# Two transformer layers on one core: updates merged into the blocks ahead of them, other shares of zero rows, 159 expert tiles

### Which function is being tuned?

```python
x = x + _layernorm(_L0_attn_ref(_layernorm(x), ...))   # delta rule, 16 heads
x = x + _layernorm(_L0_ffn_ref(_layernorm(x), ...))    # 64 experts, top 6, and a shared one
x = x + _layernorm(_L1_attn_ref(_layernorm(x), ...))   # causal attention with rotary
x = x + _layernorm(_L1_ffn_ref(_layernorm(x), ...))    # gated, 2 of 4 kept
...
scores = jax.nn.softmax(x @ w_router.T, axis=-1)
topw, topi = jax.lax.top_k(scores, K)
combine = jnp.zeros((T, E), x.dtype).at[jnp.arange(T)[:, None], topi].add(topw)
def body(acc, ws):
    g, v, o, cw = ws
    return (acc + cw[:, None] * _swiglu(x, g, v, o), None)
routed, _ = jax.lax.scan(body, jnp.zeros_like(x), (wg, wv, wo, combine.T))
shared = _swiglu(x, swg, swv, swo)
return (routed + shared).reshape(b, s, h)
```

### What was edited?

The update behind the delta rule's output, and the last one behind the feed-forward, are no phases of their own any more: their instructions are appended to the block of the phase in front, behind a wait for the statistics (VectorE) and for y (ScalarE). The loads of the router's and the shared expert's weights move from the first update to the head of the routing's SyncE stream. SyncE writes 55 zero rows and ScalarE 9. The expert pipelines have 159 steps instead of 160, so the rest behind their loops changes too: with an unrolling of 16, TensorE's last 19 steps stand behind its loop instead of 4.

```diff
-XT = 160
+XT = 159
...
 def phase_update(nc, st, y, tag, ahead):
 
     with ExitStack() as ctx:
...
+        tools = opener(nc, ctx, tag)
         block = ctx.enter_context(nc.Block())
...
+        update(nc, st, block, tools, y, ahead)
+
+
+def update(nc, st, block, tools, y, ahead, agg_before=None, y_before=None):
...
+    @block.scalar
+    def _(act):
+        if y_before is not None:
+            act.wait_ge(*y_before)
+        finish_stats(nc, st, act, None, eps, root, rstd)
+        normalise(st, act, y, shift, shifted, yn)
...
+    @block.vector
+    def _(dve):
+        if agg_before is not None:
+            dve.wait_ge(*agg_before)
+        finish_stats(nc, st, None, dve, eps, root, rstd)
+        find_shift(st, dve, shift, shifted)
...
-def phase_delta_out(nc, st, ot, wo, onw, y):
+def phase_delta_out(nc, st, ot, wo, onw, y, ahead):
...
         sb, ps, sem = opener(nc, ctx, "do")
+        updating = opener(nc, ctx, "up1")
...
+        update(nc, st, block, updating, y, ahead, (agg, NT), (y_ok, NT))
...
-    LATE = NE - 12
+    LATE = NE - 9
...
     @block.sync
     def _(sp):
+        wr.load(sp)
+        ws.load(sp)
         sp.wait_ge(pad_ok, 1)
 
         zero_rows(sp, range(LATE))
...
-def phase_ffn(nc, st, wgu, wd, y):
+def phase_ffn(nc, st, wgu, wd, y, out):
...
         sb, ps, sem = opener(nc, ctx, "ff")
+        ending = opener(nc, ctx, "la")
...
+        last(nc, st, block, ending, y, out, (agg, NT), (y_ok, NT + 1))
+
+
+def last(nc, st, block, tools, y, out, agg_before, y_before):
...
+    @block.scalar
+    def _(act):
+        act.wait_ge(*y_before)
+        finish_stats(nc, st, act, None, eps, root, rstd)
+        normalise(st, act, y, shift, shifted, yn)
...
+    @block.vector
+    def _(dve):
+        dve.wait_ge(*agg_before)
+        finish_stats(nc, st, None, dve, eps, root, rstd)
+        find_shift(st, dve, shift, shifted)
...
-                phase_delta_out(nc, st, ot, wo, gain, y)
+                phase_delta_out(nc, st, ot, wo, gain, y, ())
...
-            phase_update(nc, st, y, "up1", (wr, ws))
...
-        phase_ffn(nc, st, wgu, wd, y)
-        phase_last(nc, st, y, out)
+        phase_ffn(nc, st, wgu, wd, y, out)
```

More of the change, by code:

```diff
@@ L230, in phase_update @@
     with ExitStack() as ctx:
[L231 to L235, removed]
-        block = ctx.enter_context(nc.Block())
[L238 to L273, removed]
@@ new lines, in phase_update, with _ @@
+        tools = opener(nc, ctx, tag)
+        block = ctx.enter_context(nc.Block())
+        update(nc, st, block, tools, y, ahead)
+def update(nc, st, block, tools, y, ahead, agg_before=None, y_before=None):
+    sb, ps, sem = tools
+    eps, root, rstd = sem("eps"), sem("root"), sem("rstd")
+    shifted, yn, x_pool, x_dve, stat, agg = (sem(n) for n in ("shifted", "yn", "x_pool", "x_dve", "stat", "agg"))
+    stats = sb("stats", [P, NT, 6])
+    shift = sb("shift", [P, NT])
+    @block.sync
+    def _(sp):
+        for w in ahead:
+            w.load(sp)
+    @block.scalar
[4 more added lines that the diff above has]
+        normalise(st, act, y, shift, shifted, yn)
+    @block.gpsimd
+    def _(pool):
+        for t in range(0, NT, 2):
+            pool.wait_ge(yn, t + 1)
+            pool.tensor_tensor(st.x[:, t, :], st.x[:, t, :], y[:, t, :], ALU.add).then_inc(x_pool, 1)
+    @block.vector
[4 more added lines that the diff above has]
+        find_shift(st, dve, shift, shifted)
+        for t in range(NT):
+            if t % 2:
+                dve.wait_ge(yn, t + 1)
+                dve.tensor_tensor(st.x[:, t, :], st.x[:, t, :], y[:, t, :], ALU.add).then_inc(x_dve, 1)
+            else:
+                dve.wait_ge(x_pool, t // 2 + 1)
+            if t > 0:
+                if (t - 1) % 2:
+                    dve.wait_ge(x_dve, t // 2)
+                dve.bn_stats(stats[:, t - 1, :], st.x[:, t - 1, :]).then_inc(stat, 1)
+        dve.wait_ge(x_dve, NT // 2)
+        dve.bn_stats(stats[:, NT - 1, :], st.x[:, NT - 1, :]).then_inc(stat, 1)
+        for t in range(NT):
+            dve.wait_ge(stat, t + 1)
+            dve.bn_aggr(st.mv[:, t, :], stats[:, t, :]).then_inc(agg, 1)
+        dve.wait_ge(agg, NT)
@@ L2157, in _ @@
             pipeline(pe, NT, 2, (1, x_part), (4, h_part), (2, gu_part), (4, y_part))
[L2160 to L2195, removed]
@@ new lines, in phase_ffn, with _ @@
+        last(nc, st, block, ending, y, out, (agg, NT), (y_ok, NT + 1))
+def last(nc, st, block, tools, y, out, agg_before, y_before):
+    sb, ps, sem = tools
+    eps, root, rstd, shifted, yn, x_pool, x_dve, o_d = (
+        sem(n) for n in ("eps", "root", "rstd", "shifted", "yn", "x_pool", "x_dve", "out"))
+    shift = sb("shift", [P, NT])
+    @block.scalar
[3 more added lines that the diff above has]
+        normalise(st, act, y, shift, shifted, yn)
+    @block.gpsimd
+    def _(pool):
+        for t in range(0, NT, 2):
+            pool.wait_ge(yn, t + 1)
+            pool.tensor_tensor(st.x[:, t, :], st.x[:, t, :], y[:, t, :], ALU.add).then_inc(x_pool, 1)
+    @block.vector
[3 more added lines that the diff above has]
+        find_shift(st, dve, shift, shifted)
+        for t in range(1, NT, 2):
+            dve.wait_ge(yn, t + 1)
+            dve.tensor_tensor(st.x[:, t, :], st.x[:, t, :], y[:, t, :], ALU.add).then_inc(x_dve, 1)
+    @block.sync
+    def _(sp):
+        for b in range(B):
+            sp.wait_ge(x_pool, TB // 2 * (b + 1))
+            sp.wait_ge(x_dve, TB // 2 * (b + 1))
+            sp.dma_start(out[b].rearrange("(t p) d -> p t d", p=P),
+                         st.x[:, b * TB:(b + 1) * TB, :]).then_inc(o_d, 16)
+        sp.wait_ge(o_d, 16 * B)
```

### What does the profiler show before the change?

How to read it: one execution, slowest core, us unless ns; L and a number is a source line. 1 busy time by engine, 2 the same in 40 slices (tenths; PEclk the granted TensorE clock), 3 DMA queues, 4 the chain that set the end, 5 groups by cost and what they waited for, 6 DMA issues and landing times. The chain is left out here.

```text
span 1577.4 us, 51352 instructions
## 1 busy us (share of the span) xinstructions
PE 1255.3 (80%) x17285; PEld 910.1 (58%) x17286; DVE 836.7 (53%) x3034; ACT 567.0 (36%) x1483; POOL 616.9 (39%) x684
## 2 busy tenths in 40 slices
PE   4868357885438389999999992397999998499994
PEld 2557357875423167777777772275776665166653
DVE  3356847435891044455544444643666663565654
ACT  3513124334311033333333330342454544433333
POOL 0110123631377536666666662352111122234343
PEclk9955559988559689999999996697999999799997
DMA  2029900000137879999998667000000000200001
GB/s 85 0 99 62 173 4 1 7 0 18 43 125 246 283 209 234 232 236 236 236 234 172 108 102 187 27 1 1 2 2 2 2 2 2 80 1 0 0 0 54
DMA packets 120956, 138.20 MB, mean 88 GB/s; under 512 B 43680, under 2 KB 105504, under 8 KB 120608
## 3 DMA queue, kind: packets, MB, share of 16 engines
q1 hardware_dynamic: 57744, 75.52, 17.8%
q0 software_dynamic: 27648, 34.21, 12.9%
q10 hardware_dynamic: 35472, 27.28, 6.7%
HBM read 140.61 MB, written 56.12 MB: 125 GB/s over the span
## 5 line engine op out<-in xcount | busy, mean ns | idle before, releaser
L1381 POOL DMA_INDIRECT sum_dram<-ro_xt_all,ex_idx x160 | 249.1, 1557 | 173.8 <-DVE ro_xt_all L1509 112.7
L1446 PE MATMUL ro_p_l<-ex_w,ro_xt 128*128 x640 | 217.9, 464 | 0.6 <-ACT ro_xt L1478 0.6
L1504 DVE TENSOR_TENSOR ex_h<-ex_sg,ro_p_l 128x176 f32<-128x176 f32 x160 | 54.1, 338 | 189.5 <-ACT ex_sg L1483 189.5
L1446 PEld LDWEIGHTS ro_p_l<-ex_w,ro_xt 128*128 128x128 f32 x640 | 110.2, 193 | 35.3 <-issue 2.0
L1844 ACT ACTIVATE at_pt<-at_p_r 128x1024 f32<-128x1024 f32 (+3 forms) x128 | 89.9, 703 | 100.6 <-PE at_p_r L1921 94.3
L1797 POOL TENSOR_SCALAR_AFFINE_SELECT at_pt<-at_pt 128x512 f32<-128x512 f32 x64 | 40.6, 634 | 216.4 <-ACT at_pt L1844 216.4
L1208 POOL DMA_INDIRECT xs_dram<-ro_rows,ro_posu x96 | 93.4, 973 | 48.8 <-issue 27.4
L1921 PE MATMUL at_p_r<-at_q,ad_kt 32*128 32x128 f32 x1280 | 108.7, 298 | 0.2 <-ACT at_pt L1844 0.2
L1488 ACT ACTIVATE ex_ht<-ro_p_r 128x256 f32<-128x256 f32 x160 | 61.3, 383 | 122.5 <-PE ro_p_r L1423 122.4
L1809 DVE TENSOR_REDUCE at_off<-at_p_r 128x2 f32<-128x768 f32 (+2 forms) x96 | 66.2, 689 | 71.4 <-PE at_p_r L1890 70.8
L1921 PEld LDWEIGHTS at_p_r<-at_q,ad_kt 32*128 32x128 f32 x1280 | 84.5, 193 | 22.4 <-issue 15.0
(11 more groups left out here) (271 smaller groups left out, 2755.5 us busy)
## 6 DMA issues: line engine op xcount, KB each, us to landing
ex_w<-in_w_x SPq DMA_DIRECT2D x160, 608.0 KB
ro_rows<-xs_dram ACTq DMA_DIRECT2D x160, 134.5 KB, 4.2
xs_dram<-zeros SPq DMA_DIRECT2D x53, 134.5 KB, 2.5
sum_dram<-zeros SPq DMA_DIRECT2D x8, 538.0 KB, 10.6
kvb_dram<-kvb SPq DMA_DIRECT2D x4, 1024.0 KB, 4.1
ex_w<-sum_dram SPq DMA_DIRECT2D x8, 512.0 KB, 8.9
mkv<-kvb_dram SPq DMA_DIRECT2D x48, 64.0 KB, 6.5
sum_dram<-ro_xt_all,ex_idx POOLq DMA_INDIRECT x160
```

The costliest lines, as they stand in the source:

```text
L1381: pool.indirect_dma_start(sum_dram[k % NS], bass.IndirectOffsetOnAxis(idx[k % YB][:, 0:1], 0), y[k % YB][:, :], None, compute_op=ALU.add). ...
L1446: last = pe.matmul(p_gv[k % 2][:, 0:2 * FE], xt[:, k % 2, c, :], w_[:, ds(w, 1), c * 2 * FE:(c + 1) * 2 * FE].rearrange("p o f -> p (o f)" ...
```

### What were the times without the change?

| | |
|---|---|
| median of three runs | 1576.45 us (1574.11 to 1577.71) |
| the profiled execution | 1579.19 us, span 1577.4 us |
| PE busy | 1255.3 us (80%) |
| DVE busy | 836.7 us (53%) |
| POOL busy | 616.9 us (39%) |
| ACT busy | 567.0 us (36%) |
| mean granted TensorE clock | 0.867 |

### Faster or slower?

The kernel needs nearly the same time, 0.34% less.

The changed kernel takes 1572.39 us (median of 11 runs), the kernel before 1577.71 us (11 runs): a ratio of 0.9966 with a 95% interval of 0.9956 to 0.9977, so 3.6 to 6.9 us less. The prediction's 7.7 us lie above that; its 1568.8 us was set against a first median of 1576.45.

The account below looks back on a forecast made before the run. The prediction took four places on the path that sets the end as the bound. Savings of 3.8 (zero rows), 2.3 (tile), 1.6 (last update) and nothing (first update) sum to 7.7 us: 1568.8 us, range 1565.0 to 1574.0.

Parts of the forecast that it names:

- the tile: Expert pipelines: one tile fewer, at 2.49 us a step and 1.86 between the last scatters, was to save 2.3 us.
- the first update: First update: 0.79 us barrier wait goes, two successive releases add 0.3, later router weights add 0.5; together nothing.
- the zero rows: Before the experts: ScalarE writing nine zero rows, not twelve, was to end its wait and start the tiles 3.8 us earlier.
- the last update: After the last aggregation: table load fits under the statistics, root 1.8 us earlier, second semaphore release gives back about 0.2.
- The longer code behind TensorE's loop: Strongest opposing case: fifteen more unrolled steps at 0.7 us instruction fetch return 10.5 us, giving 1579 us; slower 0.05.

### Why was the prediction right about the direction and too large?

The prediction was 7.7 us less, 1568.8 us, with a range of 1565.0 to 1574.0 us. Measured were 1572.39 us beside 1577.71 us, 5.3 us less (3.6 to 6.9), and 4.5 us less in a second measurement (1572.33 beside 1576.86). Direction and range held. Of its four terms the tile (2.3 us) and the first update (nothing) held, the zero rows (3.8 us) and the last update (1.6 us) were too large.

**The main cause.** One tile fewer and the experts' earlier start make the kernel faster, and the merges do not. The tile is the surer part: from the first to the last of GpSimd's scatters of results it is 393.04 us in each of four traces with 160 tiles and 390.55 us in four of five with 159 (391.15 in the fifth), a step of 2.49 us. The earlier start, by the new split of zero rows, brings the experts' first gate product (VectorE's product of the first tile's gate with its values) 1.05 us forward in one pair of traces and 3.1 us in another, counted from GpSimd's last scatter of rows (22.14 to 21.09 us, 23.80 to 20.67 us), and the first scatter of results 0.6 and 1.9 us. Together that is 3.1 and 4.4 us, beside 5.3 and 4.5 us measured in the two cases. What is left of the 5.3 us is smaller than the spread of stages that the change doesn't touch (the stretch from the second update to the last aggregation alone took 565.9 to 569.0 us). Each part alone, against a kernel before of 1581.03 us in a third measurement, had a ratio of 0.9997 (the tile), 0.9985 (the zero rows) and 1.0006 (the merges), each interval about 0.1% to 0.17% either way. The product of the three is 0.9988, 1.9 us less; the changed kernel with one wait of its last update moved took 3.6 us less there, of which that move is worth 1.33 us. The shares are read from the traces: the times agree with them, but don't prove them.

**The zero rows were to give 3.8 us; this step failed in size.** It said that ScalarE's wait ends about 5 us behind its last zero row, so that three rows fewer, 1.26 us each, bring the wait's end forward by all of it. It named the right wait: in all nine traces ScalarE's first load of rows comes 0.73 to 0.76 us after the last zero row has landed, and the scattered rows have landed before. ScalarE did stop 4.7 us earlier, 3.7 of them its own. But the landing, the time from the issue of a transfer until all of it is written, is no constant: the last zero row took 7.4 us from issue to landing instead of 5.6, and 6.7 instead of 5.3 in the second pair of traces. The rows are not fewer: the same transfers only come from another queue, and they run on DMA engines that are already full (a busy share of 1.00 or more from 530 to 550 us in the kernel before), beside the weights of 608 KB an expert. That the weights hold them up is shown: with SyncE's loads of weights held until the zero rows had landed, the last zero row landed in 4.2 us, the first gate product came 16.4 us behind the last scatter instead of 20.7 to 21.1, and the kernel took 1569.57 us beside 1572.33 us. And without weights the DMA engines still were 0.89 busy from 541 to 545 us, at 205 GB/s. The Trainium skill says this in DMA: Bandwidth & Descriptors, Issuing engines are not separate DMA queues: transfers begun by several engines run on the same 16 DMA engines, and starting them on more engines saves only the time it takes to issue them. The traces agree: counted from the last scatter ScalarE was done issuing 4.0 and 3.6 us earlier in the two pairs, and 2.2 us of that reached the load of rows (13.2 to 11.0 us in both). In the third measurement 0.2 us reached the first gate product (26.3 us in both traces with the new split, 26.7 and 26.2 in those with the old).

**The tile was to give 2.3 us**, from a step of 2.49 us in the steady pipeline and 1.86 us between the last scatters. It gave a full step, 2.49 us, as the last spacings are 2.27, 1.86, 1.86 and 1.86 us with either count of tiles. Only in the kernel with this change alone the trace has 1.9 us. The longer code behind TensorE's loop, which was to be the way to a slower kernel, cost nothing that shows: 393.04 us less one step of 2.49 us is the 390.55 us that the changed kernel takes.

**The last update was to give 1.8 us at its root and 0.2 back; it gave 0.54 and took 0.52.** The step said that in one block the table load fits under the statistics. The barrier did go: the root starts 2.75 us after the aggregation's start instead of 3.29. But the table load of 1.28 us stayed in the chain. The merge put a second wait, for y, ahead of the root, and the table load waited for VectorE's step of the root: it started at 1558.09, just behind that step's end at 1558.01, while ScalarE had been free since 1556.15. With the wait for y moved behind the root, which leaves one wait ahead of it, the load started 0.02 us behind the last copy of y, and the root 1.42 us after the aggregation's start. That is 1.33 us less for one line moved. The Trainium skill, in ScalarE: Activation LUTs, What ACT_TABLE_LOAD costs, gives about 1283 ns for the load and about 1380 ns more for a drain, 2.66 us in all. The traces agree on the load (1.28 us) and differ on the drain: the root starts 1.30 us after the load's start. The second release of semaphores and its barrier took 0.52 us where 0.2 were put down.

**The first update was to come out at nothing**, and did: 0.75 us less for the barrier, 0.47 more for the second release, 0.33 more because TensorE waits for the router's weights. They are now asked for 1.8 us ahead of its first transpose, which in all five traces with this change starts 0.04 to 0.05 us after they have landed.

Open is why the zero rows land so differently: the last one took 9.6 to 14.2 us from issue to landing in the third measurement, which ran on a chip of its own, and 5.3 to 7.4 us in the first two, with either split and the weights not held. Open is also why the landing grew with the new split, as the weights flowed beside the zero rows in both kernels. Splitting the zero rows further was not tried.

### What carries over to other kernels?

Moving transfers to another engine's queue saves issue time only; where the DMA engines are full, ask which transfers the wait needs, and hold back the ones that nobody needs yet: holding the weights here gained 2.8 to 4.3 us, the new split 0.2 to 3.1 us at the first gate product. When a phase is merged into the one in front, the barrier goes, but its release of semaphores comes again somewhere, and a new wait ahead of an activation can keep its table load in the chain, as the one for y did here for 1.33 us: put waits that the function doesn't need behind it. An upper bound on the count of padded tiles is worth one exact calculation, as the last tile was a full step of 2.49 us.

### What did the runs show of the hardware that was not expected?

- A zero-row transfer of 134.5 KB from ScalarE took 6.0 us from issue to landing (median, 530 to 548 us) in the changed kernel and 4.8 us with the weights held; the median over all of SyncE's in the kernel before is 2.5 us.
- With the weights held, the DMA share falls to 0.03 from 545 to 547 us, and yet the wait for the zero rows and scatters ends only at 547.16: the last zero row landed at 546.41, and 0.75 us passed from there to the first load of rows, as in every trace (0.73 to 0.76).
- A switch of ScalarE's table cost the load alone: with the load at 1558.09 for 1.28 us the root started at 1559.39.
